# The last group's probabilities turned by VectorE and carried by transfers, with its scores begun at the second half tile

### Which function is being tuned?

```python
def _L0_attn_ref(hidden_states, Wqkv, Wo):          # 8 samples x 256 tokens, 32 query and 8 key heads of 128
    qkv = jnp.einsum('bsh,oh->bso', hidden_states, Wqkv)
    ...                                              # split into xq, xk, xv; rotary embedding on xq and xk
    scores = jnp.einsum('bqhd,bkhd->bhqk', xq, xk) * scale
    scores = jnp.where(causal[None, None, :, :], scores, jnp.float32(-1e+30))
    probs = jax.nn.softmax(scores, axis=-1)
    out = jnp.einsum('bhqk,bkhd->bqhd', probs, xv).reshape(b, s, N_HEADS * HEAD_DIM)
    return jnp.einsum('bsd,hd->bsh', out, Wo)

x = x + _L0_attn_ref(_L0_cond_ref(x, ...), L0_attn_Wqkv, L0_attn_Wo)
x = x + _L0_ffn_ref(_L0_cond2_ref(x, ...), ...)
```

### What does the change do?

In the last body the eight score steps follow half tiles 1 to 8 instead of 6 to 13, and VectorE and ScalarE have an order of their own there. The last group's probabilities are turned by VectorE and carried by transfers as in the bodies; TensorE's 24 transposes in each chunk go. TensorE attends blocks 0 to 2 at once, then does the last two half tiles of the projection before, three parts of its own, blocks 3 to 5, and the fourth part. The post stage's attention output lies in the first two quarters of `wide`, and the adapters of the second stage trade places with it. SyncE carries tile 1 in only after tile 2 is out, and loads a body's tile 9 after the carrying.

```diff
+LAST_SCORES_FROM = 1
...
-        own_b = in_wide("own_b", 0, [3 * OWN, UC], F32R)
-        own_b_raw = in_wide("own_b_raw", QUARTER, [3 * OWN, UC])
-        own_a_raw = in_wide("own_a_raw", QUARTER + 4800, [P, CS, KT, R])
-        own_h = in_wide("own_h", 2 * QUARTER, [3 * OWN, CHUNK], F32R)
+        own_b = in_wide("own_b", 2 * QUARTER, [3 * OWN, UC], F32R)
+        own_b_raw = in_wide("own_b_raw", 3 * QUARTER, [3 * OWN, UC])
+        own_a_raw = in_wide("own_a_raw", 3 * QUARTER + 4800, [P, CS, KT, R])
+        own_h = in_wide("own_h", 0, [3 * OWN, CHUNK], F32R)
...
-        def o_t(hl, h):
-            return wide[:, 2 + hl, h, :]
+        def o_t(sec, hl, h):
+            return wide[:, (0 if sec.kind == "post" else 2) + hl, h, :]
...
                 move_v(pre)
                 for n in range(2):
                     move_out(pre, n)
-                for n in range(2):
-                    move_in(pre, n)
+                move_in(pre, 0)
                 def first_tiles(sec, n0):
                     move_out(sec, 2)
-                    load_stream(c, n0, TILES["pre"] + 9)
+                    move_in(sec, 1)
                     move_out(sec, 3)
                     move_in(sec, 2)
                     move_in(sec, 3)
+                    load_stream(c, n0, TILES["pre"] + 9)
...
                     for n in range(2):
                         move_out(sec, n, 4)
-                    for n in range(2):
-                        move_in(sec, n, 4)
+                    move_in(sec, 0, 4)
                     load_stream(c, g * (TILES["body"] // RING), TILES["pre"] + 18)
...
                 load(c, FORMED_AT // RING, 0, formed[KT])
+                move_out(post, 0)
+                move_out(post, 1)
+                move_in(post, 0)
+                move_out(post, 2)
+                move_in(post, 1)
+                move_out(post, 3)
+                move_in(post, 2)
+                move_in(post, 3)
                 load(c, FORMED_AT // RING, 1, stream[FORMED_AT])
-                sp.wait_ge(s_ready, post.value("s_ready", 0))
+                sp.wait_ge(mm_ready, post.value("mm_ready", 0))
                 sp.wait_ge(adapters_ready, 16 * 2 * SAMPLES)
...
-            def turn_probs(sec, i, two_banks=False):
-                b, kt, qt = BLOCKS[i]
-                bank = ptb1 if two_banks and i % 2 else ptb
-                pe.wait_ge(p_ready, sec.value("p_ready", b * QT + qt + 1 - CS * QT))
-
-                pe.wait_ge(ptb_read, sec.value("ptb_read", max(i - 1, 0) if two_banks else i))
-                for h in range(HG):
-                    last = nc.tensor.transpose(bank[:, h * P:(h + 1) * P], probs[:, b, qt, kt, h, :],
-                                               ident)
-                last.then_inc(ptb_ready, 1)
-
-            def attend(sec, i, moved=False):
+            def attend(sec, i):
                 b, kt, qt = BLOCKS[i]
                 pe.wait_ge(ptb_read, sec.value("ptb_read", i + 1))
                 if kt == 0:
                     pe.wait_ge(o_read, sec.value("o_read", b * QT + qt - 1))
-                p_hi, p_lo = (p_place(i), probs_low[:, b, qt, kt, :]) if moved else (p_t[:, i % 2, 0, :], p_t[:, i % 2, 1, :])
                 last = product(ob[:, qt, :], v_tok[:, 0, b * QT + kt, :], v_tok[:, 1, b * QT + kt, :],
-                               p_hi, p_lo, kt == 0, kt == qt)
-                if kt == qt:
-                    last.then_inc(o_ready, 1)
-                elif moved:
-                    last.then_inc(p_used, 1)
+                               p_place(i), probs_low[:, b, qt, kt, :], kt == 0, kt == qt)
+                last.then_inc(o_ready if kt == qt else p_used, 1)
...
-            def body(sec, tiles=KT):
+            def body(sec, tiles=KT, scores_from=6):
                 for step in range(12):
                     qkv(sec, step // 2, step % 2, 0, 0)
                     if 0 <= step - ATTEND_FROM < len(BLOCKS):
-                        attend(sec, step - ATTEND_FROM, moved=True)
+                        attend(sec, step - ATTEND_FROM)
                 pe.wait_ge(o_read, sec.value("o_read", 4))
                 for i in range(tiles):
                     for half in range(2):
                         project_half(sec, i, half)
-                        if 6 <= 2 * i + half < 14:
-                            scores(sec, 2 * i + half - 6, 0)
+                        if 0 <= 2 * i + half - scores_from < 8:
+                            scores(sec, 2 * i + half - scores_from, 0)
...
-                turn_probs(sec, 0, two_banks=True)
-                turn_probs(sec, 1, two_banks=True)
+                for i in range(3):
+                    attend(sec, i)
                 for half in range(2):
                     project_half(before, KT - 1, half)
-                for i in range(4):
+                pe.wait_ge(o_read, sec.value("o_read", 2))
+                for n in range(HALVES - 1):
+                    part(n)
+                for i in range(3, 6):
                     attend(sec, i)
-                    turn_probs(sec, i + 2, two_banks=True)
-                pe.wait_ge(o_read, sec.value("o_read", 2))
-                part(0)
-                attend(sec, 4)
-                part(1)
-                attend(sec, 5)
-                for n in range(2, HALVES):
-                    part(n)
+                part(HALVES - 1)
                 pe.wait_ge(o_read, sec.value("o_read", 4))
...
+                if last:
+                    early_scores(sec)
+                    return
...
+            def early_scores(sec):
+                softmax_exp(sec, 0)
+                act.wait_ge(mm_ready, sec.value("mm_ready", 8))
+                split_hi(sec, 11)
+                softmax_exp(sec, 1)
+                softmax_exp(sec, 2)
+                act.wait_ge(mm_ready, sec.value("mm_ready", 10))
+                split_hi(sec, 12)
+                v_hi(sec)
+                softmax_exp(sec, 3)
+                act.wait_ge(mm_ready, sec.value("mm_ready", 12))
+                split_hi(sec, 13)
             def last_group(sec):
-                for i in range(6):
-                    probs_hi(sec, i, (ptb, ptb1)[i % 2])
-                    if i in (2, 3, 4):
-                        write_o_hi(sec, i - 2)
+                for i in range(3):
+                    moved_hi(sec, i)
+                write_o_hi(sec, 0)
+                write_o_hi(sec, 1)
+                for i in range(3, 6):
+                    moved_hi(sec, i)
+                write_o_hi(sec, 2)
...
-            def body(sec, tiles=KT):
+            def body(sec, last=False):
...
+                if last:
+                    early_scores(sec)
+                    return
...
+            def early_scores(sec):
+                add_projection(sec, 0, 6)
+                softmax_low(sec, 0, 0)
+                softmax_max(sec, 0, 0)
+                split_lo(sec, 10)
+                softmax_low(sec, 1, 0)
+                softmax_max(sec, 1, 0)
+                add_projection(sec, 1, 6)
+                softmax_max(sec, 2, 0)
+                softmax_max(sec, 3, 0)
+                softmax_rsum(sec, 0)
+                softmax_low(sec, 4, 0)
+                softmax_max(sec, 4, 0)
+                add_projection(sec, 2, 6)
+                split_lo(sec, 11)
+                turn_probs(sec, 0, 4)
+                softmax_low(sec, 5, 0)
+                softmax_max(sec, 5, 0)
+                softmax_rsum(sec, 1)
+                softmax_max(sec, 6, 0)
+                add_projection(sec, 3, 6)
+                softmax_max(sec, 7, 0)
+                softmax_rsum(sec, 2)
+                turn_probs(sec, 1, 4)
+                split_lo(sec, 12)
+                softmax_rsum(sec, 3)
+                add_projection(sec, 4, 6)
+                turn_probs(sec, 2, 4)
+                v_lo(sec, 7)
+                turn_probs(sec, 3, 4)
+                add_projection(sec, 5, 6)
+                split_lo(sec, 13)
+                moved_lo(Section("post", sec.c), 0)
+                add_projection(sec, 6, 6)
...
             def last_group(sec, before):
-                for i in range(6):
-                    probs_lo(sec, i, (ptb, ptb1)[i % 2])
-                    if i in (2, 3, 4):
-                        write_o_lo(sec, i - 2)
-                    if i == 3:
-                        add_projection(before, KT - 1, 6)
-                add_part(sec, 0)
-                add_part(sec, 1)
+                moved_lo(sec, 1)
+                moved_lo(sec, 2)
+                write_o_lo(sec, 0)
+                write_o_lo(sec, 1)
+                add_projection(before, KT - 1, 6)
+                for i in range(3):
+                    moved_lo(sec, 3 + i)
+                    add_part(sec, i)
+                write_o_lo(sec, 2)
                 write_o_lo(sec, 3)
-                add_part(sec, 2)
```

More of the change, by code:

```diff
@@ L108 @@
     "s_read":     (10, 8, 1, 1),
-    "ptb_ready":  (2, 0, 8, 0),
+    "ptb_ready":  (2, 0, 2, 0),
     "v_turned":   (1, 1, 0, 0),
```

(81 more changed lines are left out.)

### What does the profiler show before the change?

One profiled execution on the slowest core, in us unless ns is written; L12 is line 12 of the kernel. 1 busy time (PEld: TensorE's weight loads), 2 busy tenths in 40 slices (PEclk: granted clock), 3 DMA queues, 4 the chain that ended last, 5 costly groups with the idle time before them and its releaser, 6 DMA issues.

```text
span 2680.6 us, 40312 instructions
## 1 busy us (share of the span) xinstructions
PE 2653.0 (99%) x12624; PEld 2227.0 (83%) x12624; DVE 1814.2 (68%) x3548; ACT 1229.9 (46%) x2481; POOL 505.7 (19%) x676
## 2 busy tenths in 40 slices
PE   8999999999999999999999999999999999999999
PEld 7987888888888888888888888888888888888887
DVE  4447777777645777777654777777764577777765
ACT  3335545545324555555423544455532455555542
POOL 0003222222002222222100322222200222222210
PEclk9999999999999999999999999999999999999999
DMA  8543444443442444444244344444334244444423
GB/s 281 196 138 126 148 143 134 140 133 121 133 157 95 146 150 140 149 136 140 72 143 150 130 140 152 135 141 133 118 127 158 99 150 149 140 148 137 141 72 134
DMA packets 222754, 373.78 MB, mean 139 GB/s; under 512 B 21297, under 2 KB 137393, under 8 KB 222129
## 3 DMA queue, kind: packets, MB, share of 16 engines
q1 hardware_dynamic: 210976, 343.85, 38.5%
q10 hardware_dynamic: 11664, 28.49, 3.0%
HBM read 306.12 MB, written 67.18 MB: 139 GB/s over the span
## 4 chain that ended last, share of the span: by engine, by line
PE 94%; DVE 2%; DMA 2%; ACT 1%; issue 1%; SPq 0%; DVEq 0%; ACTq 0%
PE mm L684 25%; PE mm L685 25%; PE mm L686 24%; PE ob L684 3%; PE ob L686 3%; PE ob L685 3%; PE ptb L684 2%; PE ptb L685 2%; PE ptb L686 2%; PE sc L694 1%; PE sc L693 1%; DMA turned_rows<-turned 1%; ACT probs L1089 1%; PE ob L689 1%; PE sc L684 1%
## 5 line engine op out<-in xcount | busy, mean ns | idle before, releaser
L684 PE MATMUL mm<-hid,w_sb 128*128 128x512 f32 (+1 forms) x1776 | 691.7, 389 | 8.2 <-DVE hid L1357 8.2
L685 PE MATMUL mm<-hid,w_sb 128*128 128x512 f32 (+1 forms) x1776 | 691.0, 389 | 0.0
L686 PE MATMUL mm<-hid,w_sb 128*128 128x512 f32 (+1 forms) x1776 | 690.8, 389 | 0.0
L1337 DVE TENSOR_TENSOR w_sb<-w_raw_sb,w_sb 128x1024 fp32r<-128x1024 f32 x395 | 548.3, 1391 | 48.9 <-ACT w_sb L1003 42.1
L1003 ACT CAST w_sb<-w_raw_sb 128x1024 fp32r<-128x1024 f32 x395 | 412.7, 1049 | 341.6 <-PE mm L686 305.4
L1315 POOL TENSOR_TENSOR turn<-turn,swap 128x512 f32<-128x512 f32 x160 | 242.6, 1516 | 1350.8 <-DVE swap L1390 1350.8
L684 PE MATMUL mm<-wide,w_sb 128*128 128x512 f32 (+1 forms) x1208 | 461.2, 382 | 0.0
L685 PE MATMUL mm<-wide,w_sb 128*128 128x512 f32 (+1 forms) x1208 | 459.5, 380 | 0.0
L686 PE MATMUL mm<-wide,w_sb 128*128 128x512 f32 (+1 forms) x1208 | 456.9, 378 | 0.0
L1309 POOL TENSOR_SCALAR probs<-probs,rsum 128x128 f32<-128x128 f32 (+1 forms) x512 | 262.9, 532 | 729.0 <-DVE rsum L1485 728.8
L684 PEld LDWEIGHTS mm<-hid,w_sb 128*128 128x128 f32 x1776 | 334.5, 188 | 76.4 <-issue 8.1
(11 more groups left out here) (296 smaller groups left out, 3478.9 us busy)
## 6 DMA issues: line engine op xcount, KB each, us to landing
w_raw_sb<-stream SPq DMA_DIRECT2D x369, 512.0 KB, 3.8
turned_rows<-turned SPq DMA_DIRECT2D x56, 512.0 KB, 3.0
probs<-turned_rows SPq DMA_DIRECT2D x224, 128.0 KB, 2.9
w_raw_sb<-formed SPq DMA_DIRECT2D x36, 512.0 KB, 5.2
turned_rows<-turned SPq DMA_DIRECT2D x56, 256.0 KB, 2.2
probs<-turned_rows SPq DMA_DIRECT2D x224, 64.0 KB, 2.4
acc<-x ACTq DMA_DIRECT2D x4, 2048.0 KB, 8.4
v_rows<-v_raw SPq DMA_DIRECT2D x32, 256.0 KB, 2.0
```

The costliest lines, as they stand in the source:

```text
L684: nc.tensor.matmul(bank, w_hi_ap, x_hi_ap, start=start, stop=False, skip_group_check=True)
L685: nc.tensor.matmul(bank, w_hi_ap, x_lo_ap, start=False, stop=False, skip_group_check=True)
L686: return nc.tensor.matmul(bank, w_lo_ap, x_hi_ap, start=False, stop=stop, skip_group_check=True)
L1337: nc.vector.tensor_tensor(lo, w_raw_sb[:, s, :], f(hi), ALU.subtract).then_inc(w_lo[s], 1)
```

### How fast was the old version?

| | |
|---|---|
| time, median of three runs | 2679.9 us |
| profiled execution: its own time / its span | 2682.5 / 2680.6 us |
| TensorE busy | 2653.0 us (99%) |
| VectorE / ScalarE / GpSimd busy | 1814.2 (68%) / 1229.9 (46%) / 505.7 us (19%) |
| granted TensorE clock, mean | 0.999 |
| transfers | 139 GB/s over the span |
| chain that ended last | TensorE 94%, VectorE 2%, DMA 2%, ScalarE 1%, issue 1% |
| the first chunk's last stage, 667 to 684 us | TensorE 15.73, VectorE 11.10, ScalarE 9.83, GpSimd 4.02 us busy of 17.00 |

### Faster or slower?

About level: a run takes 0.26% more time than it did.

The changed kernel takes 2688.97 us (median of 19 runs, 2684.36 to 2691.73), the kernel before 2681.89 us (19 runs). The ratio is 1.0026, 95% interval 1.002 to 1.0033: 7 us slower, where 6 us faster were forecast (2674 us, from the three runs with a median of 2679.9), and outside the range of 2664 to 2681 us. The profiled executions differ in the same way, 2686.0 us of span against 2680.6.

What follows compares the result with a forecast made beforehand. TensorE, busy 99% of the span, was taken to bound the kernel. Of 3.4 us removed a chunk (13.6 over four), waits give most back, keeping about 1.5 a chunk, 6 in all: 2674 us, range 2664 to 2681.

Steps and rivals of the forecast that it cites:

- What is removed, 3.4 us a chunk: Each chunk's last stage on TensorE: 24 transposes, 2.4 us, and a 0.99 us idle for the probabilities' low part go.
- some 2 to 3 us: TensorE's wait ahead of block 0, from 667.6 us until VectorE subtracts its low part, near 670.
- hold blocks 1 and 2 a little: Tile 1's blocks, 3.0 us out and about as long in, arrive about when block 0 does, slightly delaying blocks 1 and 2.
- I keep about 1.5 us a chunk, 6 us in all: Net gain in each chunk's last stage after waits give back most of the 3.4 us removed; 6 us in all.
- should cost nothing: SyncE's new order in the bodies is free, since the delayed weight tile is used much later.
- The strongest way to the other side: Carried blocks and VectorE's queue stand later than counted; TensorE waits 4.5 us in each chunk; kernel ends at 2684 us.

### Why was the prediction wrong?

The forecast was 2674 us, 6 us faster; measured were 7 us slower (2688.97 against 2681.89 us, ratio 1.0026). The main cause is this: the last group's probabilities, carried by transfers, come too late for where TensorE attends to them. TensorE idles 3.3 to 3.7 us for them in each chunk, in two pieces with three matmuls between them. With 0.49 us more for a part of the last group these waits alone eat up the 3.7 us a chunk that the change removes. And the idling makes the granted clock fall to half (1.2 GHz) for 7 to 14 matmuls in each chunk, which is what makes the kernel slower: with the waits filled by matmuls that nobody reads, and nothing else changed, the clock stayed at 1.00 and the kernel took 2680.74 us, ratio to before 0.9998 where the change has 1.0026.

- **What is removed, 3.4 us a chunk.** The prediction took 2.4 us for 24 transposes and 1.0 us for a wait. This held, and a second wait of 0.28 us went with them. The wait of 0.99 us goes without the carrying too: with the scores begun early and nothing else, it was gone and the last stage 1.3 us shorter.
- **Block 0 waits "some 2 to 3 us".** It waited 2.79 us, and for the reason given: VectorE's last turn at 664.63, then a projection tile, a weight tile, and the low part at 667.56.
- **Tile 1's blocks "hold blocks 1 and 2 a little".** They cost 0.55 to 0.93 us behind block 0, but their transfers set how long the two waits are together. With block 0's low part subtracted first its wait fell to 1.21 us, the next grew to 2.47, the sum stayed 3.68, and the kernel took 2687.45 us.
- **"I keep about 1.5 us a chunk, 6 us in all."** This is the step that failed: 3.4 us removed less what the waits cost. It failed twice. First, the waits' own length was taken too small. Keeping 1.5 us leaves 1.9 us for them, less than the prediction's own 2 to 3 us for block 0 with a little on top, which leave 1.4 us at the most. Measured were 3.3 to 3.7 us for the probabilities and 0.49 us for the part of the last group, which was not foreseen; over four chunks that is 8.5 us more than 1.9 us a chunk. Another 0.57 us, for the projection tile that VectorE reads after the last reciprocal, falls in the last body. Second, it priced a wait at its own length and put the clock behind it at nothing. The matmuls behind the waits took 0.43 us each in place of 0.23, which by the timelines costs 1.6, 1.4, 2.8 and 1.5 us in the four chunks, 7.3 us in all. For chunk 1 the sum of the last stage becomes 2.79 + 0.89 + 0.49 of waits and 1.6 of low clock, less 0.99 + 0.28 of the old waits and 2.4 of transposes: 2.1 us longer, measured 36.15 - 33.98 = 2.17.
- **SyncE's order "should cost nothing".** True, and too little said: it gains. Alone it took 2674.97 us, ratio 0.9981 (0.9972 to 0.999). With it a wait of TensorE in the first body is shorter (2.28 us before, 1.34 with it, first chunk), behind which the kernel before also ran at half clock in two of its chunks. Put back to the old order in the changed kernel, it cost only 1.6 us by the medians; its size there is not settled.
- **The strongest way to the other side** took the carried blocks and VectorE to be late, with 4.5 us of waiting a chunk and 2684 us in the end. It named the right mechanism and nearly the right length: with the two waits that were not foreseen TensorE waits 4.4 to 4.8 us a chunk. The time came out longer for lack of the clock.

The Trainium skill, "TensorE: Matmul & The Clock Gate", section "What's actually happening", says that TensorE's clock follows how busy the engine has recently been and knows two levels, full and half. The trace agrees: 0.83, 0.83, 0.70 and 0.83 over the four stretches of 10 us, single matmuls at 0.43 or 0.23 us and nothing steady in between. In the same section the Trainium skill says of the start of a kernel that how many matmuls run slowly differs from run to run. Here, in the middle of the kernel, it differs between chunks of one run: 7, 6, 13 and 7 are slow in full, and one or two in part.

What was open to TensorE instead is shown as well: with the last tile of the projection before put ahead of blocks 0 to 2, it had 2.7 us of work for the time of the transfers, the clock stayed up there, and the kernel took 2677.31 us (0.9987). That is still no better than SyncE's order alone or the early scores alone (2675.21 us, 0.9984). Those two together, with TensorE's transposes kept, were not run, so what the carried turn is worth on top of both stays open.

### What carries over to other kernels?

Where TensorE is 99% busy, work taken from it and sent round through other engines and transfers must arrive before TensorE gets to it, so sum the whole chain, out and in again, against the instruction that uses it, and look for work that can stand in between. Price a wait of about 2 us, as here, with what comes after it: look for its like in the trace before, and read the distance of the starts behind it. Check, too, that the price of the waits in the sum is the one that was worked out for them. A change of several parts should be timed part by part; here two parts gained 4 to 6 us each by themselves, and with the third the whole was 7 us slower.

### What was not expected of the hardware?

- A wait of about 2 us could already be followed by half clock: 2.28 and 2.08 us in the first bodies of chunks 1 and 2 of the kernel before were, 2.04 us in chunk 4 was not, with the same work around it. With the old order put back into the changed kernel 1.99 us was, and 1.66 was not. The length of one wait doesn't settle it.
- In the last group the clock did not fall at the wait itself: after 2.79 us of idling three matmuls still ran 0.23 to 0.33 us apart, and it was behind the second, shorter wait that they ran 0.43 us apart.
- Fifteen matmuls a chunk whose result nobody reads took 8 us off the changed kernel (2680.74 against 2688.97 us; 7.5 by the ratios).
